# Four of sixteen output experts among the next batch's input experts, in three fp32r passes

**Trace summary.** The page is one execution under the profiler, slowest core; times in us unless marked ns, Lnnn a source line. Parts: engine busy times, 40 slices in busy tenths (PEclk is TensorE's granted clock), DMA queues, the critical chain, the costliest instruction groups (busy, mean ns, idle before and its releaser), DMA issues. The chain is left out here.

```text
span 1677.4 us, 24265 instructions
## 1 busy us (share of the span) xinstructions
PE 1487.3 (89%) x8213; PEld 1045.6 (62%) x8213; DVE 1201.1 (72%) x2586; ACT 884.8 (53%) x1622; POOL 179.3 (11%) x172
## 2 busy tenths in 40 slices
PE   6999989899699999988979999999999989979307
PEld 5777775666466666566647877666766656645107
DVE  3889876697577767557756576867686568877895
ACT  2756644787366666466642333333333237857893
POOL 3111011112000000021410000000000011130000
PEclk9999999999699999999999999999999999989758
DMA  5000000421112211152202333543244411200001
GB/s 179 1 1 1 0 1 4 117 58 39 57 57 82 89 57 57 67 171 57 59 16 102 126 143 109 202 167 140 112 187 176 151 50 47 55 20 0 0 0 51
DMA packets 37901, 126.20 MB, mean 75 GB/s; under 512 B 10269, under 2 KB 13597, under 8 KB 26782
## 3 DMA queue, kind: packets, MB, share of 16 engines
q1 hardware_dynamic: 37790, 124.78, 21.6%
HBM read 103.38 MB, written 2.49 MB: 63 GB/s over the span
## 5 line engine op out<-in xcount | busy, mean ns | idle before, releaser
L1017 DVE TENSOR_REDUCE mP_a<-psY_a 128x8 f32<-128x512 f32 x192 | 125.5, 686 | 71.8 <-PE psY_a L843 71.6
L761 ACT ACTIVATE probs_a<-psX_a 128x512 f32<-128x512 f32 x192 | 112.8, 596 | 98.0 <-PE psX_a L870 96.3
L1838 ACT ACTIVATE xsh_f<-xs_f 128x512 fp32r<-128x512 f32 x128 | 79.9, 631 | 159.6 <-DVE xs_f L2083 159.5
L1595 DVE SCALAR_TENSOR_TENSOR g_f<-psU_f,cols_f1w,t_f 128x512 f32<-128x512 f32 (+1 forms) x104 | 78.0, 750 | 61.8 <-ACT t_f L1411 60.0
L1949 PE MATMUL psX_f<-xs_f,wo_f2w 128*128 128x512 f32 x256 | 119.6, 598 | 2.1 <-DVE xs_f L2083 1.5
L870 PE MATMUL psX_a<-xs_a,ks_a 128*128 128x256 f32 x384 | 95.6, 331 | 10.1 <-ACT xs_a L750 10.1
L1411 ACT ACTIVATE t_f<-psU_f,cols_f1w 128x512 f32<-128x512 f32 (+1 forms) x104 | 71.2, 685 | 54.0 <-PE psU_f L1481 53.4
L1496 PE MATMUL psO_f<-h_f,w_f1w 128*128 128x512 f32 x192 | 98.4, 595 | 0.4 <-DVE h_f L1607 0.4
L1024 DVE RECIPROCAL heads_a<-psV_a 128x256 f32<-128x256 f32 x48 | 84.2, 1753 | 17.9 <-PE psV_a L883 17.8
L843 PE MATMUL psY_a<-ks_a,xs_a 96*128 96x256 f32 x384 | 90.8, 337 | 4.2 <-DMA xs_a<-ql_a 2.7
L2087 DVE TENSOR_TENSOR xsl_f<-xs_f,xsh_f 128x512 fp32r<-128x512 f32 x128 | 87.8, 686 | 7.7 <-ACT xsh_f L1838 6.3
(11 more groups left out here) (439 smaller groups left out, 3948.1 us busy)
## 6 DMA issues: line engine op xcount, KB each, us to landing
spread_f<-f_routes SPq DMA_DIRECT2D x16, 1024.0 KB, 5.7
wq_f2w<-f_routes SPq DMA_DIRECT2D x16, 1024.0 KB, 4.7
wk_f2w<-f_routes SPq DMA_DIRECT2D x16, 1024.0 KB, 4.7
wv_f2w<-f_routes SPq DMA_DIRECT2D x16, 1024.0 KB, 4.7
ring_f2w<-f_routes SPq DMA_DIRECT2D x16, 1024.0 KB, 4.6
xs_a<-qh_a SPq DMA_DIRECT2D x168, 64.0 KB, 2.0
xs_a<-ql_a SPq DMA_DIRECT2D x84, 64.0 KB, 2.0
xs_a<-probs_a SPq DMA_DIRECT2D x36, 64.0 KB, 2.0
```

The source lines that it names most:

```text
L761: nc.scalar.activation(probs[:, b % 2, g, :, :], psX[g % 2][:].rearrange("p (e t) -> p e t", e=2), ACT.Exp, scale=float(dv) ** -0.5).then_ ...
L1017: nc.vector.tensor_reduce(mP[:, b % 2, h // 2, col:col + 8], psY[h % 2][:].rearrange("p (h k) -> p h k", h=8), axis=AX.X, op=ALU.max).then ...
L1595: nc.vector.scalar_tensor_tensor(g_[r, g % 2, :], psU[g % 2][r, 0, :], cols[r, k:k + 1], t3[r, g % 2, :], ALU.add, ALU.mult).then_inc(s("h ...
L1838: nc.scalar.activation(xsh[:, e % RING, :], xs[:, e % RING, :], ACT.Copy).then_inc(s("x_high").sem, 1)
```

**Starting point.**

| what | value |
|---|---|
| time before, median of three runs | 1678.5 us (1675.51 to 1680.8) |
| the profiled execution: its time, its span | 1679.44 us, 1677.4 us |
| mean granted TensorE clock, share of full | 0.957 |
| busy over the whole span: TensorE, VectorE, ScalarE, GpSimd | 89%, 72%, 53%, 11% |
| fp32 matmul of the output experts (L1949) | 256 records for 128 matmuls, from 990.8 to 1354.1 us |
| VectorE idle ahead of L2087 (`xsl`) | 7.7 us, of which 6.3 for ScalarE's `xsh` |

**Computes.**

```python
HID, HD, E, MIN_E = (128, 128, 16, 2)
rw = _gating(hidden_states, sim_matrix, gates).reshape(b, t, E)
q = jnp.einsum('btc,ech,bte->bth', hidden_states, q_proj, rw)
k = jnp.einsum('btc,ech,bte->bth', hidden_states, k_proj, rw)
v = jnp.einsum('btc,ech,bte->bth', hidden_states, v_proj, rw)
scores = jnp.einsum('bqh,bkh->bqk', q, k) * scale      # causal mask follows
attn = jax.nn.softmax(scores, axis=-1)
ao = jnp.einsum('bqk,bkh->bqh', attn, v)
out = jnp.einsum('bth,ehc,bte->btc', ao, o_proj, rw)
```

**Patch.** Output experts 0 to 3 of the batch before leave the output stage and stand behind input experts 1, 3, 5 and 7 of the current batch. There they go through the same three steps as an input expert (scale, high part, low part) and through three fp32r passes with a split weight (`woh`, `wol`, made once on GpSimd) into `psX`, in place of one fp32 matmul. The last batch's output experts stay together in fp32. The attention steps in the output stage move from experts 1, 2, 5, 7, 9 to 5, 6, 9, 11, 13 on TensorE, from 1, 3, 5 to 5, 7, 9 on VectorE, and the layer norm steps there from 10, 12, 14 to 12, 14, 15. Ring slots and routing buffers are now taken in the order of use instead of by the expert's number.

```diff
+        O_AT = {1: 0, 3: 1, 5: 2, 7: 3}
+        NO = len(O_AT)
+        slots, uses = [], []
+        for j in range(ITERS + 1):
+            if j < ITERS:
+                for e in range(E):
+                    slots.append(("q", j, e))
+                    if j and e in O_AT:
+                        slots.append(("o", j, O_AT[e]))
+            if j:
+                slots += [("o", j, e) for e in range(NO if j < ITERS else 0, E)]
...
+            def read(n, kind, j, g):
+                batch = j if kind == "q" else j - 1
+                sp.wait_ge(s("routes_kept").sem, s("routes_kept").at(16 * (batch + 1)))
+                if n >= 4:
+                    old, oj, og = uses[n - 4]
+                    sp.wait_ge(s("scaled").sem, s("scaled").at(slot[old, oj, GROUP * og + GROUP - 1] + 1))
+                sp.dma_start(spread[n % 4], routes[batch, g * GROUP * T4:(g + 1) * GROUP * T4].partition_broadcast(P))\
+                    .then_inc(s(f"spread{n % 4}").sem, 16)
...
@@ GpSimd
+            nc.gpsimd.tensor_copy(woh[:], wo[:, 0:NO, :]).then_inc(s("wo_high").sem, 1)
+            pool.wait_ge(s("wo_high").sem, s("wo_high").at(1))
+            nc.gpsimd.tensor_tensor(wol[:], wo[:, 0:NO, :], woh[:], ALU.subtract).then_inc(s("wo_split").sem, 1)
...
@@ ScalarE, main
+                    high_part(slot["q", j, e])
+                    if j and e in O_AT:
+                        high_part(slot["o", j, O_AT[e]])
...
@@ TensorE
+            def out_in_passes(j, e):
+                n = slot["o", j, e]
+                if e == 0:
+                    pe.wait_ge(s("ffn_outT").sem, s("ffn_outT").at(j - 1))
+                    if j == 1:
+                        pe.wait_ge(s("wo_split").sem, s("wo_split").at(1))
+                pe.wait_ge(s("x_split").sem, s("x_split").at(passes["o", j, e] + 1))
+                for m, (wp, xp) in enumerate(((wol, xsh), (woh, xsl), (woh, xsh))):
+                    ins = nc.tensor.matmul(psX[:], wp[:, e, :], xp[:, n % RING, :], start=e == 0 and m == 0, stop=False)
+                ins.then_inc(s("hidden").sem, 1)
...
-                for e in range(E):
+                for e in range(0 if j == ITERS else NO, E):
...
+                    if j and e in O_AT:
+                        out_in_passes(j, O_AT[e])
...
-                stages = {1: lambda: scores(j), 2: lambda: v_to_tokens(j), 5: lambda: (probs_T(j, 0), probs_T(j, 1)),
-                          7: lambda: (probs_T(j, 2), probs_T(j, 3)), 9: lambda: attend(j)}
+                stages = {5: lambda: scores(j), 6: lambda: v_to_tokens(j), 9: lambda: (probs_T(j, 0), probs_T(j, 1)),
+                          11: lambda: (probs_T(j, 2), probs_T(j, 3)), 13: lambda: attend(j)}
...
@@ VectorE, main
-                    scale_by(qn(j, e), q_use(j), e, xT[:, q, :])
+                    scale_by("q", j, e, xT[:, q, :])
                     if e:
-                        low_part(E * j + e - 1, e - 1)
+                        low_part(slots[slot["q", j, e] - 1])
+                    if j and e in O_AT:
+                        if e == 1:
+                            dve.wait_ge(s("ao_ready").sem, s("ao_ready").at(j))
+                        scale_by("o", j, O_AT[e], aoT[:, 1 - q, :])
+                        low_part(("q", j, e))
...
-                stages = {1: lambda: maxima(j), 3: lambda: (normalise(j, 0), normalise(j, 1)),
-                          5: lambda: (normalise(j, 2), normalise(j, 3))}
+                stages = {5: lambda: maxima(j), 7: lambda: (normalise(j, 0), normalise(j, 1)),
+                          9: lambda: (normalise(j, 2), normalise(j, 3))}
                 if has_second_next(j):
-                    stages.update({10: lambda: front_ln(j + 2), 12: lambda: front_xn(j + 2), 14: lambda: front_norm(j + 2)})
+                    stages.update({12: lambda: front_ln(j + 2), 14: lambda: front_xn(j + 2), 15: lambda: front_norm(j + 2)})
```

More of the change, by code:

```diff
@@ L96 @@
     "k_proj", "k_high", "kmax", "kmax_ready", "stacked0", "stacked1", "stacked2", "stacked3", "mP_zeroed", "v_zeroed", "v_proj", "k_spread", "k_ready", "max_T", "max_ready",
-    "ones_row", "hidden_down", "w3_scales", "w3_steps", "var_half", "rstd_half", "nb_ready", "xn_act", "xn_dve", "scale_ready", "x_scaled",
+    "ones_row", "hidden_down", "wo_high", "wo_split", "w3_scales", "w3_steps", "var_half", "rstd_half", "nb_ready", "xn_act", "xn_dve", "scale_ready", "x_scaled",
     "gate_int", "gated", "gs_scaled", "o_made", "o_scaled", "o_int", "spread0", "spread1", "spread2", "spread3", "scores_T", "bv_ready", "bv_proj",
@@ L1710, in layer2_ffn @@
         RING = 4
+        woh, wol = sb("woh", [P, 4, P], F32R), sb("wol", [P, 4, P], F32R)
         xs = sb("xs", [P, RING, T4])
@@ L1725, in layer2_ffn @@
         block = ctx.enter_context(nc.Block())
+        O_AT = {1: 0, 3: 1, 5: 2, 7: 3}
[9 more added lines that the diff above has]
+                slots += [("o", j, e) for e in range(NO if j < ITERS else 0, E)]
+        for kind, j, e in slots:
+            if (kind, j, e // GROUP) not in uses:
+                uses.append((kind, j, e // GROUP))
+        slot = {key: n for n, key in enumerate(slots)}
+        in_passes = [key for key in slots if key[0] == "q" or (key[2] < NO and key[1] < ITERS)]
+        passes = {key: n for n, key in enumerate(in_passes)}
+        use = {key: n for n, key in enumerate(uses)}
         def qn(j, e):
-            return e if isinstance(j, int) and j == 0 else 2 * E * j - E + e
+            return slot["q", j, e - 1] + 1
         def on(j, e):
[L1735 to L1742, removed]
+            return slot["o", j, e - 1] + 1
         def run_mains(eng, main):
@@ L1762, in write @@
                 sp.dma_start(routes[j].rearrange("(e t) -> e t", e=E), rwT[:, j % 2, :]).then_inc(s("routes_kept").sem, 16)
[L1764 to L1784, removed]
+            def read(n, kind, j, g):
[6 more added lines that the diff above has]
+                    .then_inc(s(f"spread{n % 4}").sem, 16)
+            for n, (kind, j, g) in enumerate(uses):
+                if kind == "q" and g == 0:
+                    write(j)
+                read(n, kind, j, g)
         @block.gpsimd
@@ L1833, in store_o, with high_part @@
                 nc.scalar.activation(oT[:], psX[:], ACT.Copy).then_inc(s("ffn_outT").sem, 1)
+            def high_part(n):
+                act.wait_ge(s("scaled").sem, s("scaled").at(n + 1))
+                nc.scalar.activation(xsh[:, n % RING, :], xs[:, n % RING, :], ACT.Copy).then_inc(s("x_high").sem, 1)
             def main(j, q):
                 for e in range(E):
-                    act.wait_ge(s("scaled").sem, s("scaled").at(qn(j, e + 1)))
-                    nc.scalar.activation(xsh[:, e % RING, :], xs[:, e % RING, :], ACT.Copy).then_inc(s("x_high").sem, 1)
+                    high_part(slot["q", j, e])
+                    if j and e in O_AT:
+                        high_part(slot["o", j, O_AT[e]])
                     if e == 1 and not is_first(j, 2):
@@ L1940, in attend @@
                 ins.then_inc(s("ao").sem, 1)
+            def out_in_passes(j, e):
[8 more added lines that the diff above has]
+                ins.then_inc(s("hidden").sem, 1)
             def mix_o(j, attention):
-                pe.wait_ge(s("ffn_outT").sem, s("ffn_outT").at(j - 1))
-                for e in range(E):
+                if j == ITERS:
+                    pe.wait_ge(s("ffn_outT").sem, s("ffn_outT").at(j - 1))
+                for e in range(0 if j == ITERS else NO, E):
                     if e in attention:
                         attention[e]()
-                    pe.wait_ge(s("scaled").sem, s("scaled").at(on(j, e + 1)))
-                    nc.tensor.matmul(psX[:], wo[:, e, :], xs[:, e % RING, :], start=e == 0, stop=e == E - 1)\
+                    n = slot["o", j, e]
+                    pe.wait_ge(s("scaled").sem, s("scaled").at(n + 1))
+                    nc.tensor.matmul(psX[:], wo[:, e, :], xs[:, n % RING, :], start=e == 0, stop=e == E - 1)\
                         .then_inc(s("hidden").sem, 1)
@@ L1956, in main @@
                         pe.wait_ge(s("pT_ready").sem, s("pT_ready").at(j * TPI))
-                    r = e % RING
-                    pe.wait_ge(s("x_split").sem, s("x_split").at(E * j + e + 1))
+                    r = slot["q", j, e] % RING
+                    pe.wait_ge(s("x_split").sem, s("x_split").at(passes["q", j, e] + 1))
                     for n, (hi_w, lo_w) in enumerate(whl):
@@ L2077, in front_weights, with scale_by, low_part @@
                 steps.end()
-            def scale_by(n, use, e, src):
+            def scale_by(kind, j, e, src):
+                n, u = slot[kind, j, e], use[kind, j, e // GROUP]
                 if e % GROUP == 0:
[L2081 to L2087, removed]
+                    dve.wait_ge(s(f"spread{u % 4}").sem, s(f"spread{u % 4}").at(16 * (u // 4 + 1)))
+                if n >= RING:
+                    dve.wait_ge(s("hidden").sem, s("hidden").at(n + 1 - RING))
```

(22 more changed lines are left out.)

**After the run.** New time over old: 1.0075, so slower.

The changed kernel takes 1691.78 us in the median of four runs (1689.13 to 1693.71), against 1677.83 us for the kernel before on the same chip: 1.0075 of it, 95% interval 1.0052 to 1.0099. It is slower by 14 us, in the direction forecast; about 5 us were forecast, and 1691 us was the upper end of the range.

A forecast was written before the change was run, and what follows sets the result against it. TensorE was taken to bound the input stage, VectorE's norm chain the end of the output stage. Five batches lose 5.0 us, the last two gain 1.4, waiting adds 1.8: about +5 us, 1683 us, range 1674 to 1691.

The forecast's parts named there:

- The main cause: End of the output stage: VectorE's norm chain starts the next input stage only about 1.8 us earlier; +1.0 us in five batches.
- the price in the input stage: Input stage: TensorE sets the pace, so four output experts at about 0.70 us each add 2.8 us per batch.
- waiting for VectorE in the input stage: Input stage: VectorE's lead of four ring slots is shortened, adding 0.3 us of TensorE waiting in six batches.
- The other side: End of the output stage: VectorE's norm chain overlaps better, TensorE's full saving shows, about 1673.5 us; chance of faster 0.22.

**Why the direction was right and the size was not.**

**What the prediction said.** TensorE sets the pace of the input stage, so 4 x 0.70 us go in there in full. In five of seven batches VectorE's layer norm chain sets the end of the output stage, so that only 1.8 us of the 3.5 us taken out come back. Together with 0.3 us of waiting in six input stages that made +5 us. Measured was +14 us (1691.8 against 1677.8; ratio 1.0075, interval 1.0052 to 1.0099). The direction came by the mechanism forecast; the size did not, since one term was too small and one was missing.

**The main cause, forecast in its first half.** The loss comes mainly from the end of the output stage: in five batches it gives back 1.82 us for 2.81 us put into the input stage, which is 5.0 us, and it leaves TensorE a gap behind which the clock fell three times, another 4.6 us that were not forecast. The next batch's first scaling stands behind the norm in VectorE's program order. At the end of an output stage VectorE waited 0.74 us for ScalarE's squares, scaled the first expert at 1125.31, and TensorE, done at 1125.68, stood idle until 1127.54. The Trainium skill, page "TensorE: Matmul & The Clock Gate", section "Architectural detail: the array is 16× 32×32, not 1× 128×128", calls ACT and DVE strict FIFO. The traces agree: the scaling stood behind the 0.74 us wait, and with the norm moved elsewhere it went ahead of the last three output matmuls. From the scores to the next first input pass the change brought 18.02 down to 16.20 us, 1.82 us for a forecast of 1.8, and by the two parts forecast: counted from the scores, the norm's last step came 1.22 us earlier, and the scaling that had followed it, 0.6 us, was already done. In the batch without such a norm it brought 17.47 to 14.03, the full 3.4 us. With the norm moved to where VectorE waits for the scores, every output stage took 14.05 us and the whole changed kernel 1677.8 us, 0.9999 of the kernel before (0.9984 to 1.0015): the loss was gone, though not by undoing the change's own cost alone, since the same move made the kernel before faster as well.

**Right: the price in the input stage.** The input stage of the last batch, the one without gating beside it, grew from 35.67 to 38.48 us, 2.81 us for 4 x 0.70.

**Mis-sized: waiting for VectorE in the input stage.** The forecast added 0.3 us, with no row behind the figure, for a shorter lead in the ring slots; measured was 0.67 us in each of six stages: 37.01 to 40.49 us is 3.48, less 2.81. The runs tie the wait to the gating: the last batch has the same ring slots and no gating beside them, and lost nothing. In the others the last output expert met the gating steps on VectorE, and TensorE waited for the low part of input expert 8. With the output experts behind inputs 1 to 4 instead, the stage took 39.80 us, which is 37.0 + 2.8 with nothing left over. The term was 4.0 us and not 1.8. The timed runs with that order, 1691.1 us, do not show the gain.

**Missed: what the gap does to the clock.** The prediction had TensorE's idle time but nothing that follows it. In three of the five stages behind a 1.87 us gap the granted clock fell from full (2.4 GHz) to 0.50 (1.2 GHz) for about 3 us, and the stage took 42.02 us in place of 40.49: 3 x 1.53 = 4.6 us. Seven unread matmuls in the gap, with VectorE untouched, kept all these input stages at the full clock in two profiles. Each of the two had a fall in the last output stage instead, behind 1.54 us of idle time that is in every kernel here, and it took 1.7 us back. So the layer became 3.2 us shorter, and the timed kernel some 3 us faster (1687.6 against 1690.9 us in runs side by side, with overlapping intervals).

**The sum with measured terms.** 5 x (2.81 - 1.82) + 2 x (2.81 - 3.43) = 3.7 us, 6 x 0.67 = 4.0 us of waiting, 4.6 us of clock: 12.3 us, where the layer in the two traces differs by 12.4. Neither of these two has a fall in the last output stage. The remaining 1.7 us between the two profiles lie outside the layer's stages, and their cause is not shown.

**The other side, as the prediction put it:** 1673.5 us if the norm overlapped better. It did not overlap by itself. Once it was made to, the changed kernel came to 1677.8 us and the kernel before, with the same move, to 1673.8 us. In the traces the layer is equally long in both (413.7 and 414.0 us), so there the shorter passes (2.8 for 3.4 us) are just eaten by the 0.67 us of waiting; the change brings no gain either way. Why the timed runs are 4 us apart stays open.

**What to carry to other kernels.**

Work that is taken out of a stage pays only if it stands on the path that ends the stage; ask which engine's program order releases the first instruction of the next stage, and count only what that chain gives back. Put work that is far ahead of its use (here a norm for two batches later) where its engine waits anyway, and not between the last item of one stage and the first of the next. And when a change opens a gap on TensorE of the order of 2 us, allow for some us at the lower clock behind it as well, as a risk: here nine of fifteen such gaps had a fall behind them. Filling the gap kept the input stages at the full clock, but a fall elsewhere took part of it back, so count the whole layer and not the stage alone.

**What the runs showed of the hardware.**

- A TensorE gap of 1.87 us, after a stage in which the granted clock was full, was followed by a fall to 0.50 in three of five cases in each of three profiles, two of the changed kernel and one with its output experts behind inputs 1 to 4. The fall showed 0.3 to 1.4 us after the first pass behind the gap. With the gap filled to 0.15 to 0.18 us (ten cases), and with the 0.30 us that the kernel before has there (five cases), no fall came.
- In the last output stage idle times of 0.78 and 1.54 us, the same in all eight profiles, came with a fall in five of them. So the idle time alone does not tell whether the clock falls.
- At the lower level an fp32r pass of 512 columns starts 0.43 us after the one before. The Trainium skill, page "TensorE: Matmul & The Clock Gate", section "Wait — 56ns, not 53.3ns?", has 426.7 ns for a matmul of that width at that level, and this trace agrees. At the full clock it has 215.7 ns, where these fp32r passes start 0.233 us apart; here the measurement decides.
- Three fp32r passes took 0.70 us, one fp32 matmul 0.86 us (3.43 us for four): the gain of the split is 0.16 us per expert, and the low part on VectorE (0.68 us) and the high part on ScalarE (0.63 us) are its price.
